# The second half of the outputs computed by rows: columns stand still, weights move

**Trace summary.** The page is one execution under the profiler, slowest core; times in us unless marked ns, Lnnn a source line. Parts: engine busy times, 40 slices in busy tenths (PEclk is TensorE's granted clock), DMA queues, the critical chain, the costliest instruction groups (busy, mean ns, idle before and its releaser), DMA issues.

```text
span 503.9 us, 5950 instructions
## 1 busy us (share of the span) xinstructions
PE 494.1 (98%) x2134; PEld 401.8 (80%) x2134; DVE 370.4 (74%) x379; ACT 224.2 (45%) x265; POOL 73.9 (15%) x107
## 2 busy tenths in 40 slices
PE   8899999999999999999999999999999999999995
PEld 3687888888878888888888888888888888888884
DVE  4999989567689546666676769666887878886744
ACT  1344566655466635354454536423223274433430
POOL 6000001112000154994250000000000000000000
PEclk9899999999999999999999999999999999999998
DMA  7999028997521899896996327943242295223323
GB/s 160 297 222 201 1 49 187 268 240 119 142 82 42 199 222 207 121 151 104 188 228 168 93 76 146 190 117 92 83 115 94 85 220 156 84 99 110 116 52 83
DMA packets 73645, 70.69 MB, mean 140 GB/s; under 512 B 10592, under 2 KB 49552, under 8 KB 73616
## 3 DMA queue, kind: packets, MB, share of 16 engines
q1 hardware_dynamic: 62432, 55.07, 45.5%
q0 software_dynamic: 7680, 12.61, 15.1%
q10 hardware_dynamic: 3504, 2.63, 2.1%
HBM read 68.19 MB, written 2.10 MB: 139 GB/s over the span
## 4 chain that ended last, share of the span: by engine, by line
PE 87%; DVE 6%; DMA 3%; ACTq 1%; ACT 1%; issue 1%; DVEq 0%
PE acc L1012 87%; DMA w_raw<-in_L_rec_Wn 2%; DVE w_lo L712 1%; DMA tiles<-in_r_field_vectors 1%; DVE tiles L677 1%; DVE x_lo L720 1%; ACT x_hi L571 1%; DVE tiles L990 1%; DVE tiles L986 1%; DVE tiles L746 0%; ACTq L125 0%; DVE tiles L781 0%; ACTq L529 0%; ACT w_hi L563 0%; ACTq L287 0%
## 5 line engine op out<-in xcount | busy, mean ns | idle before, releaser
L1012 PE MATMUL acc<-x_hi,w_hi 128*128 128x512 f32 x704 | 274.3, 392 | 2.5 <-ACT x_hi L571 2.0
L1012 PE MATMUL acc<-x_lo,w_hi 128*128 128x512 f32 x704 | 274.4, 390 | 0.0
L1012 PE MATMUL acc<-x_hi,w_lo 128*128 128x512 f32 x704 | 274.2, 390 | 0.0
L1012 PEld LDWEIGHTS acc<-x_hi,w_hi 128*128 128x128 f32 x704 | 132.6, 188 | 33.1 <-issue 5.8
L1012 PEld LDWEIGHTS acc<-x_hi,w_lo 128*128 128x128 f32 x704 | 132.4, 188 | 27.8
L1012 PEld LDWEIGHTS acc<-x_lo,w_hi 128*128 128x128 f32 x704 | 132.5, 188 | 27.2
L720 DVE TENSOR_TENSOR x_lo<-tiles,x_hi 128x1024 fp32r<-128x1024 f32 x68 | 82.9, 1220 | 23.0 <-ACT x_hi L571 19.9
L571 ACT CAST x_hi<-tiles 128x1024 fp32r<-128x1024 f32 (+1 forms) x68 | 71.5, 1051 | 54.6 <-PE acc L1012 40.0
L565 ACT CAST w_hi<-w_raw 128x1024 fp32r<-128x1024 f32 x39 | 41.1, 1053 | 78.7 <-PE acc L1012 78.7
L715 DVE TENSOR_TENSOR w_lo<-w_raw,w_hi 128x1024 fp32r<-128x1024 f32 x39 | 47.6, 1220 | 37.4 <-ACT w_hi L565 37.4
L563 ACT CAST w_hi<-w_raw 128x512 fp32r<-128x512 f32 x48 | 27.4, 620 | 55.7 <-PE acc L1012 54.2
(11 more groups left out here) (68 smaller groups left out, 170.8 us busy)
## 6 DMA issues: line engine op xcount, KB each, us to landing
tiles<-in_r_field_vectors SPq DMA_DIRECT2D x44, 256.0 KB, 7.9
w_raw<-in_L_rec_Wo SPq DMA_DIRECT2D x64, 128.0 KB, 2.8
w_raw<-in_L_rec_Wa SPq DMA_DIRECT2D x60, 128.0 KB, 2.9
landing<-in_r_field_vectors SPq DMA_DIRECT2D x24, 256.0 KB, 5.7
w_raw<-in_L_rec_Wa POOLq DMA_DIRECT2D x48, 128.0 KB, 7.9
w_raw<-in_L_rec_Wa SPq DMA_DIRECT2D x8, 512.0 KB, 4.0
w_raw<-in_L_rec_Wo SPq DMA_DIRECT2D x8, 512.0 KB, 3.8
w_raw<-in_L_rec_Wn SPq DMA_DIRECT2D x6, 512.0 KB, 6.2
```

The costliest lines, as they stand in the source:

```text
L1012: return nc.tensor.matmul(banks[:, b, :], w[:, b * P:(b + 1) * P], x_tile, start=start, stop=stop, skip_group_check=True)
```

**Timings so far.**

- time, median of 3 runs: 505.37 us (505.11 to 507.16)
- profiled execution: 505.68 us, span 503.9 us
- TensorE matmul busy: 494.1 us (98%), 2134 matmuls
- TensorE weight load: 401.8 us (80%)
- VectorE / ScalarE / GpSimd busy: 370.4 (74%) / 224.2 (45%) / 73.9 us (15%)
- chain of work that ended last: TensorE 87%, VectorE 6%, DMA 3%
- granted TensorE clock: 0.993 of full speed

**Task.**

```python
t = jnp.tanh(jax.nn.relu(x_not @ Wn1 + bn1) @ Wn2 + bn2)
iv = field_vectors.at[:, not_idx, :].set(t)
def pair_fuse(pairs, W1, b1, W2, b2):
    v = jnp.concatenate([jnp.take(iv, pairs[:, 0], axis=1), jnp.take(iv, pairs[:, 1], axis=1)], axis=-1)
    return jax.nn.relu(v @ W1 + b1) @ W2 + b2
and_out = pair_fuse(and_pairs, Wa1, ba1, Wa2, ba2)
or_out = pair_fuse(or_pairs, Wo1, bo1, Wo2, bo2)
sum_res = and_out.sum(axis=1) + or_out.sum(axis=1) + jnp.einsum('bfh,f->bh', iv, remaining)
return sum_res / count
```

**Modification.** In the second half of the outputs the split columns are the standing operand and the split weights move, so a bank holds 128 samples by 512 features. The weights of these eight pairs are split without the rearrangement by 32s. The second half of "rest" is turned by VectorE one pair after the first half ends, and sixteen copies issued by GpSimd bring it into rows. `finish_rows` adds it in one instruction for a bank and has no transpose; the rows are stored by bank, the last one in two parts by SyncE and ScalarE.

```diff
--- before.py
+++ after.py
@@ -163,6 +163,10 @@
     res_t = xt[:, BLK:2 * BLK, :]
     res = xt[:, 0:BLK, :].rearrange("p (h a) b -> p h (a b)", h=2).rearrange(
         "p h (j n) -> p h j n", n=P)
+
+
+    rest_runs = res[:, 1, :, :].rearrange("p (g q) n -> p g q n", q=NQ)
+    rest_rows = xt[:, BLK + HB:2 * BLK, :]
 
 
     scratch = xt[:, 5 * BLK, :]
@@ -228,6 +232,8 @@
     step_sem = sem("vector_steps")
     rest_step = sem("rest_steps")
     res_t_ready = sem("res_t_ready")
+    rest_turned = sem("rest_half_turned")
+    rest_landed = sem("rest_rows_landed")
     res_ready = sem("res_ready")
     stored = sem("out_stored")
 
@@ -301,6 +307,11 @@
 
         load_block(eng, 1, 0, p, quarters)
         load_block(eng, 1, 1, p, quarters)
+
+    def store_rows(eng, t, part):
+
+        eng.wait_ge(res_ready, HB + t + 1)
+        eng.dma_start(out[t * P:(t + 1) * P, HALF:][part], rest_rows[part, t, :]).then_inc(stored, DMA)
 
     @block.sync
     def _(sp):
@@ -393,14 +404,14 @@
             if n in (OUT0 + 2, OUT0 + 3):
                 field_half(SPARE, n - OUT0 - 2)
 
-        for half, first, last in ((0, 0, HB), (1, 0, HB // 2), (1, HB // 2, HB)):
-            sp.wait_ge(res_ready, half * HB + last)
-            for i in range(NQ):
-                col = half * HALF + i * P
-                sp.dma_start(
-                    out[:, col + first * Q:col + last * Q].rearrange("(j c) h -> c j h", c=Q),
-                    res[i * Q:(i + 1) * Q, half, :, first * Q:last * Q]).then_inc(stored, DMA)
-        sp.wait_ge(stored, 3 * NQ * DMA)
+        sp.wait_ge(res_ready, HB)
+        for i in range(NQ):
+            sp.dma_start(out[:, i * P:(i + 1) * P].rearrange("(j c) h -> c j h", c=Q),
+                         res[i * Q:(i + 1) * Q, 0, :, :]).then_inc(stored, DMA)
+        store_rows(sp, 0, slice(0, P))
+        store_rows(sp, 2, slice(0, P))
+        store_rows(sp, 3, slice(0, P // 2))
+        sp.wait_ge(stored, (NQ + 5) * DMA)
 
     @block.gpsimd
     def _(pool):
@@ -451,6 +462,13 @@
                     add_block(layer, step, p)
             for p in range(1, per):
                 add_block(layer, 4, p)
+
+
+        pool.wait_ge(rest_turned, HB // 2)
+        for i in range(NQ):
+            for q in range(NQ):
+                pool.dma_start(rest_rows[q * Q:(q + 1) * Q, :, i * P:(i + 1) * P],
+                               rest_runs[i * Q:(i + 1) * Q, :, q, :]).then_inc(rest_landed, DMA)
 
     def columns_first(layer, step):
 
@@ -657,7 +675,7 @@
         for n in range(OUT0, PAIRS):
             q = (n - OUT0) % BLK
             w_landed_for(n)
-            w_hi(n, raws[FILLS[n].slot], True)
+            w_hi(n, raws[FILLS[n].slot], n < OUT0 + BLK)
             if n == OUT0:
                 act.wait_ge(and_added, 4)
 
@@ -667,6 +685,9 @@
             x_hi(X_OUT0 + n - OUT0, out_columns(q))
             if n - OUT0 in (0, 1):
                 or_hidden(n - OUT0)
+
+        store_rows(act, 1, slice(0, P))
+        store_rows(act, 3, slice(P // 2, P))
 
     @block.vector
     def _(dve):
@@ -972,27 +993,36 @@
                 add_rest()
                 add_rest()
 
-        def finish(half, blocks):
-            for b in blocks:
-                blk = half * HB + b
-                if half == 0:
-
-                    dve.wait_ge(rest_step, (SPARE + 1) * HB)
-                    dve.wait_ge(pairs_done, OUT0 + BLK)
-                elif b < HB - 1:
-                    dve.wait_ge(tail_banks, b + 1)
-                else:
-                    dve.wait_ge(pairs_done, PAIRS)
-                nc.vector.scalar_tensor_tensor(res_t[:, blk, :], psum[1 - half][:, b, :], inv[:, 0:1],
-                                               rest[:, blk, :], ALU.mult, ALU.add
-                                               ).then_inc(res_t_ready, 1)
-                dve.wait_ge(res_t_ready, blk + 1)
-                nc.vector.transpose(res[:, half, :, b * Q:(b + 1) * Q],
-                                    res_t[:, blk, :].rearrange("p (j c) -> p j c", c=Q)
-                                    ).then_inc(res_ready, 1)
+        def turn_rest(p):
+
+            dve.wait_ge(rest_step, (SPARE + 1) * HB)
+            b = 2 * p
+            nc.vector.transpose(res[:, 1, :, b * Q:(b + 2) * Q].rearrange("p j (u r) -> p u j r", r=Q),
+                                rest[:, HB + b:HB + b + 2, :].rearrange("p u (j c) -> p u j c", c=Q)
+                                ).then_inc(rest_turned, 1)
+
+        def finish(b):
+
+
+            dve.wait_ge(rest_step, (SPARE + 1) * HB)
+            dve.wait_ge(pairs_done, OUT0 + BLK)
+            nc.vector.scalar_tensor_tensor(res_t[:, b, :], psum[1][:, b, :], inv[:, 0:1], rest[:, b, :],
+                                           ALU.mult, ALU.add).then_inc(res_t_ready, 1)
+            dve.wait_ge(res_t_ready, b + 1)
+            nc.vector.transpose(res[:, 0, :, b * Q:(b + 1) * Q],
+                                res_t[:, b, :].rearrange("p (j c) -> p j c", c=Q)).then_inc(res_ready, 1)
+
+        def finish_rows(t):
+
+            if t < HB - 1:
+                dve.wait_ge(tail_banks, t + 1)
+            else:
+                dve.wait_ge(pairs_done, PAIRS)
+            nc.vector.scalar_tensor_tensor(rest_rows[:, t, :], psum[0][:, t, :], inv[:, 0:1],
+                                           rest_rows[:, t, :], ALU.mult, ALU.add).then_inc(res_ready, 1)
 
         for n in range(OUT0, PAIRS):
-            w_lo(n, raws[FILLS[n].slot], True)
+            w_lo(n, raws[FILLS[n].slot], n < OUT0 + BLK)
             x_lo(X_OUT0 + n - OUT0, out_columns((n - OUT0) % BLK))
             j = n - OUT0
             if j in (4, 5):
@@ -1001,9 +1031,14 @@
             elif j < BLK:
                 add_rest()
                 add_rest()
-            elif j < BLK + 1 + HB and j > BLK:
-                finish(0, (j - BLK - 1,))
-        finish(1, range(HB))
+            elif j == BLK:
+                for p in range(HB // 2):
+                    turn_rest(p)
+            elif j < BLK + 1 + HB:
+                finish(j - BLK - 1)
+        dve.wait_ge(rest_landed, NQ * NQ * DMA)
+        for t in range(HB):
+            finish_rows(t)
 
     @block.tensor
     def _(pe):
@@ -1089,22 +1124,34 @@
                 pe.wait_ge(c_ready, 12 * HB)
             pair(n, psum[1 - half], q == 0, q == BLK - 1)
 
-        for n in range(OUT0, PAIRS - 1):
-            half, q = divmod(n - OUT0, BLK)
+        def row_triple(n, u, t, start, stop):
+
+            w_h, w_l, x_h, x_l = tiles(n, u)
+            cols = slice(t * P, (t + 1) * P)
+            for k, (a, b) in enumerate(((x_h, w_h), (x_l, w_h), (x_h, w_l))):
+                last = nc.tensor.matmul(psum[0][:, t, :], a[:, cols], b, start=start and k == 0,
+                                        stop=stop and k == 2, skip_group_check=True)
+            return last
+
+        for q in range(BLK):
             if q == 0:
-                pe.wait_ge(c_ready, (13 + half) * HB)
-            pair(n, psum[1 - half], q == 0, False if half else q == BLK - 1)
-
-
-        hi_waits(PAIRS - 1)
-        lo_waits(PAIRS - 1)
-        for b in range(HB):
-            for u in range(2):
-                last = triple(PAIRS - 1, u, b, psum[0], False, u == 1)
-            if b < HB - 1:
-                last.then_inc(tail_banks, 1)
-            else:
+                pe.wait_ge(c_ready, 13 * HB)
+            pair(OUT0 + q, psum[1], q == 0, q == BLK - 1)
+        pe.wait_ge(c_ready, 14 * HB)
+        for n in range(OUT0 + BLK, PAIRS):
+            hi_waits(n)
+            lo_waits(n)
+            if n < PAIRS - 1:
+                for u in range(2):
+                    for t in range(HB):
+                        last = row_triple(n, u, t, n == OUT0 + BLK and u == 0, False)
                 last.then_inc(pairs_done, 1)
+            else:
+
+                for t in range(HB):
+                    for u in range(2):
+                        last = row_triple(n, u, t, False, u == 1)
+                    last.then_inc(tail_banks if t < HB - 1 else pairs_done, 1)
 
     block.__exit__(None, None, None)
 
```

More of the change, by code:

```diff
@@ L1090, in _ @@
             pair(n, psum[1 - half], q == 0, q == BLK - 1)
-        for n in range(OUT0, PAIRS - 1):
-            half, q = divmod(n - OUT0, BLK)
-            if q == 0:
-                pe.wait_ge(c_ready, (13 + half) * HB)
-            pair(n, psum[1 - half], q == 0, False if half else q == BLK - 1)
-        hi_waits(PAIRS - 1)
-        lo_waits(PAIRS - 1)
-        for b in range(HB):
-            for u in range(2):
-                last = triple(PAIRS - 1, u, b, psum[0], False, u == 1)
-            if b < HB - 1:
-                last.then_inc(tail_banks, 1)
-            else:
-                last.then_inc(pairs_done, 1)
+        def row_triple(n, u, t, start, stop):
[6 more added lines that the diff above has]
+        for q in range(BLK):
+            if q == 0:
+                pe.wait_ge(c_ready, 13 * HB)
[8 more added lines that the diff above has]
```

(7 more changed lines are left out.)

**After the run.** New time over old: 0.9956, so close to no change.

The changed kernel takes 503.69 us (median of 7 runs, 503.17 to 504.24) against 505.6 us for the kernel before beside it (median of 7): a ratio of 0.9956, 95% interval 0.9944 to 0.9967, 1.9 us less. The profiled execution took 503.92 us with a span of 502.1 us.

The account below looks back on a forecast made before the run. TensorE, busy in 98% of the span, was taken as the bound. The tail was to end at 498.8 + 2.9 = 501.7 us, 2.2 us less, longer runs perhaps another 0.2; predicted 503.0 us, between 501.9 and 504.6.

Parts of the forecast that it names:

- The step that nothing changes up to the last matmul: Second half of the outputs: same count of matmuls and weight loads, so no change expected up to TensorE's last matmul.
- the new casts of the weights: Weight casts of the second half: narrower and faster, freeing time of engines that TensorE does not wait for; no gain given.
- The step that one transpose less saves 0.74 us: Tail on VectorE: the last combine (0.71 us) is followed directly by the store, without a transpose; 0.74 us saved.
- The step on the stores: Last stores: 256 KB issued in two queues at once saves nearly all of 1.5 us; longer runs perhaps another 0.2 us.
- The step that the copies of the rest land well before they are needed: GpSimd's sixteen copies, 1.0 or 1.2 us each, are issued by about 475 us and land well before 493.89.
- The rival: Copies go one after another at 2.75 us each, land near 500 or later: about 509 us; slower by over 0.5%: 0.08.

**Why the prediction was right, and which term was mis-sized.**

The main cause of the 1.9 us is the tail behind the last matmul. From the end of TensorE's last bank (128 partitions by 512 values in PSUM) to the end of the span the kernel before took 5.93 us and the changed one 3.88 us. Each bank now needs no transpose behind its combine (the instruction that adds the rest), and the last store carries 256 KB in runs of 2 KB instead of 512 KB in runs of 256 B. With the old tail put back behind the new matmuls (transposes, two banks at a time, four issues, runs of 256 B; what it stores is not the result, but the same bytes) the kernel took 506.12 us, no less than the 505.7 us of the kernel before beside it. Its tail was 6.30 us, of which about 0.4 us was a late start of the first combine that the kernel before does not have.

**The step that nothing changes up to the last matmul.** Held. The stretch of the second half holds 193 matmuls in 43.5 us at the full granted clock (1.00) in both traces. The last bank ended at 497.97 before and 498.22 after, and between 497.67 and 498.74 in the six experiments, so 0.25 us is within what executions differ by. The forecast called the new casts of the weights narrower; they are wider, one of 128x1024 in 1.05 us where two of 128x512 took 1.14 us, and TensorE, busy throughout, waited for neither.

**The step that one transpose less saves 0.74 us.** Held: from the last bank's end to the next store 1.58 us became 0.78, 0.80 less. With the transposes put back alone the kernel took 504.64 us, 0.95 over the changed one; 0.43 us of its longer tail was a late start of the first combine, and with that removed the tail was 0.82 us longer.

**The step on the stores:** the last of four issues starts 1.5 us behind the transpose, two queues at once take nearly all of that away, and longer runs perhaps another 0.2 us. This is the mis-sized term, and its reason was off. The stores gave 1.25 us, not 1.5 to 1.7. The distance from the last issue to the end was taken as fixed at 2.9 us, but the runs show it vary with what is stored last: 128 KB in each of two queues landed in 2.4 and 2.7 us and the end came 3.1 us behind their issue, while with the last bank in four issues of 64 KB in one queue the median piece landed in 1.7 us and the end came 2.1 us behind the last issue. Four issues put back alone therefore cost 0.31 us of tail (503.93 us), not 1.5. Storing two banks together, twice the last bytes, added 0.46 us, and runs of 256 B another 0.61 us. The forecast gave the bytes nothing and the runs 0.2 us, without a working; that the term came out near its size is in part luck, because what the issues fell short by these two made up. In the trace of before the last 512 KB kept the DMA engines nearly full from 500.38 to 503.03 us: it was the transfer that ended last, 2 us behind the start of the last issue (501.0). The steps of 0.46 and 0.61 us rest on one trace each; the timed runs of those two kernels, 504.79 and 505.12 us with ratios of 0.9982 both, do not tell them apart.

The Trainium skill, page "DMA: Bandwidth & Descriptors", section "Why small descriptors are slow (HBM only)", puts the overhead of a piece of 256 B at 27%, 3 of 11 cycles. By that, as an estimate that takes the long runs as free of it, their 2.3 us for 512 KB would become 3.2 (11 for 8). The traces show 2.8 us, the same direction but less, and the measurement decides; the spacing of the issues is part of both figures.

**The step that the copies of the rest land well before they are needed.** Held, with more room than forecast: 0.55 us of issue each, not 1.0 to 1.2, all issued by 468.1 us, when the first combine came at 494.56. The rival, copies at 2.75 us each and a kernel of 509 us, did not occur: the 2.75 us were durations of other transfers that overlapped, 48 of them in 48.6 us.

**The sum.** Forecast were 503.0 us and 2.4 us less than the median known then; measured were 503.69 us and 1.9 us less. In the two profiled executions the gain was 1.8 us: 2.05 us of tail, less the 0.25 us by which TensorE ended later. Of what is missing, the stores' term is 0.25 to 0.45 us; whether TensorE's 0.25 us is in the medians too is not shown.

Of the 3.1 us that remain behind the last issue, the bytes moved in about 1.05 us (500.2 to 501.25); the rest is 1.2 us before the first byte and 0.85 us behind the last one, 0.4 of that behind the later landing (501.7). The Trainium skill, page "DMA: Bandwidth & Descriptors", section "Anatomy of one DMA — SWDGE (gpsimd) path" gives a fixed cost of about 2.0 us for one transfer issued by GpSimd. The trace agrees roughly: the sixteen copies of 64 KB issued by GpSimd landed 2.4 us behind their issue (median), their movement included. For the later of the last two stores, issued by ScalarE, 2.7 us less the 1.05 us of movement leave 1.65 us.

**What to carry to other kernels.**

In a kernel that TensorE fills, look at what stands between the last matmul and the last byte, and lay out the last outputs so that the bank can be stored as it is: the transpose (0.80 us), half of the last bytes (0.46) and the short runs (0.61) were each worth about half a microsecond or more in the traces here. Before crediting issues, see whether the DMA engines are full behind them: here four issues of 64 KB in place of two of 128 KB cost only 0.31 us, because the smaller pieces landed sooner, in 1.7 us and not 2.4 and 2.7. A data movement taken off the tail is free where engines have idle time early: here VectorE's transposes and GpSimd's copies of the rest were issued 26 us and more before the first combine, and TensorE waited for neither.

**What the runs showed of the hardware that was not expected.**

A wait of VectorE for a semaphore that had long been reached, directly ahead of the wait for the bank, went with a first combine 0.42 us behind its bank, in all six traces with the wait there. With the wait two pairs earlier, in one trace, it started with the bank (VectorE's idle time before it fell from 3.73 to 3.30 us). In the changed kernel this costs nothing, since its VectorE waits again for each later bank. With the transposes put back VectorE has no slack between banks, and there the earlier wait made the tail 0.43 us shorter in the traces, while the timed medians, 504.64 and 504.55 us, do not show it. Why the wait takes that time was not tried.

A bank of 256 KB in one issue landed in 2.0 us, while the last bank's two parts of 128 KB in two queues landed in 2.4 and 2.7 us. The last bank in one issue was not run, so whether the second queue helps here at all stays open.
